# Four graph layers: mask and rows spread by TensorE, whole-group loads, norms per piece, and a new order on every engine

### What does this kernel compute?

```
x  = layernorm(x + attention0)   # softmax_masked((x W0) x^T * adj) x ; mask over the keys, from nodemask
x  = layernorm(x + layer1)       # adj (x W1) + b1
x  = layernorm(x + layer2)       # GRU cell; its input is [x_conv, x_nmp], its state is x
     # x_conv = relu(bn2(conv17(relu(bn1(conv1(x))))) + x), convolutions over the nodes
     # x_nmp  = A relu(x Wmsg^T + bmsg), A = exp(-|s_n - s_m|^2), s = x Wse^T + bse (3 wide)
x  = layernorm(x + layer3)       # relu(D^-1/2 adj D^-1/2 (x W3^T + b3))
```

### What does the change do?

The mask is loaded once as one row of 2,048 integers, compared with zero on one partition, and spread over the partitions by four matmuls with a row of ones; ScalarE takes them times 1e30. The bias rows are loaded as one row and spread in the same way. Each group's inputs come in one transfer, and the convolution's weights now stand right behind the first group's inputs and the matrices. The split weights are cut into ten pieces; VectorE takes the low parts of the first five, GpSimd of the other five. Norm statistics are finished per piece (two graphs in the first group of layers 0 and 1 and in the last group of layers 2 and 3), VectorE adds epsilon, and GpSimd begins with the power. The lists of stages of TensorE, ScalarE, VectorE and GpSimd are in a new order; their first parts are shown.

```diff
+U_ODD = U_CONV2 + 1
+PIECES = [(U_CONV1, 1, 1), (U_CONV2, 5, 2), (U_CONV2 + 10, 4, 2), (U_ODD, 4, 2), (U_ODD + 8, 4, 2),
+          (U_SUM, 4, 1), (U_SUM + 4, 4, 1), (U_IH_CONV, 3, 1), (U_IH_NMP, 3, 1), (U_HH, 3, 1)]
+CONV1, EVEN_A, EVEN_B, ODD_A, ODD_B, SUM_A, SUM_B, GATES_A, GATES_B, GATES_C = range(len(PIECES))
+FIRST_OF_SUMS = SUM_A
...
-        mask_in = sb("mask_in", [GRAPHS * P], I32)
+        mask_bits = w_lo[0:1, 0:GRAPHS * P]
+        rows_in = ctx.enter_context(nc.sbuf_tensor("rows_in", [1, 3 * P + SE], F32))
+        one_row = ctx.enter_context(nc.sbuf_tensor("one_row", [1, P], F32R))
+        mask_row = inputs[0:1, GROUPS - 1, :, :].rearrange("p k c -> p (k c)").bitcast(I32)
         deg = sb("deg", [GRAPHS])
         deg_safe = sb("deg_safe", [GRAPHS])
...
+        def mask_bank(g):
+
+            return (ps_2, ps_h, ps_n, ps_z)[g]
+
...
+        def units(tile, i):
+
+            first, count, step = PIECES[i]
+            return tile.rearrange("p (u c) -> p u c", c=P)[:, first:first + (count - 1) * step + 1:step]
+
+        def split_ready(eng, i):
+
+            eng.wait_ge(s_whi, i + 1)
+            if i < FIRST_OF_SUMS:
+                eng.wait_ge(s_wlo, i + 1)
+            else:
+                eng.wait_ge(s_wlo_pool, i - FIRST_OF_SUMS + 1)
 
         def free(eng, sema, value):
...
+            sp.dma_start(mask_row, mask_d).then_inc(s_mask_in, 16)
+            sp.dma_start(rows_in[:, :], rows_d).then_inc(s_rows_in, 16)
             sp.dma_start(w0[:, :], w0_d).then_inc(s_w0, 16)
-            load(XT, 0)
+            load(0)
+            sp.dma_start(matrices[:, 0:4 * P], matrices_d[:, 0:4 * P]).then_inc(s_matrices, 16)
+            sp.dma_start(staging[:, 0:U_IH_CONV * P], conv_d).then_inc(s_conv_w, 16)
             sp.dma_start(vecs[:, :], vecs_d).then_inc(s_vecs, 16)
...
+            sp.dma_start(staging[:, U_IH_CONV * P:U_SUM * P], gates_d).then_inc(s_gates_w, 16)
+            load(2)
+            sp.wait_ge(s_mask_bits, 1)
+            load(3)
 
 
...
+            def spread_mask(g):
+
+                if g == 0:
+                    pe.wait_ge(s_one_row, 1)
+                    pe.wait_ge(s_mask_bits, 1)
+                pe.matmul(mask_bank(g)[:, :], one_row[:, :], mask_bits[:, g * W:(g + 1) * W], start=True, stop=True).then_inc(s_maskps, 1)
+
+            def spread_rows():
+
+                pe.wait_ge(s_rows_in, 16)
+                pe.wait_ge(s_one_row, 1)
+                pe.wait_ge(s_mask, 1)
+                pe.matmul(mask_bank(0)[:, 0:3 * P + SE], one_row[:, :].bitcast(F32), rows_in[:, :], start=True, stop=True).then_inc(s_rowsps, 1)
+
...
+                if a == FRONT[2][0]:
+                    pe.wait_ge(s_mask, GROUPS)
                 pe.matmul(bank0(a)[:, cols(a, b)], w0[:, :], part(XT, a, b), start=True, stop=True).then_inc(s_interps, 1)
...
                 free(pe, s_res1, front(earlier(bank1, FRONT, a)))
+                if a == FRONT[1][0]:
+                    pe.wait_ge(s_mask, GROUPS)
...
-            interp(0, 2); interp(2, 4); scores(0, 2); scores(2, 4); turn_prob(0, 2); turn_prob(2, 4); attend(0, 2)
-            attend(2, 4); interp(4, 8); centred_weights(); scores(4, 8); aggregate(0, 2); aggregate(2, 4); weigh1(0, 2)
-            weigh1(2, 4); interp(8, 12); turn_prob(4, 8); attend(4, 8); turn_x2(0); scores(8, 12); conv1(0); message(0)
...
+            spread_mask(0); spread_mask(1); spread_mask(2); spread_rows(); spread_mask(3); interp(0, 2); interp(2, 4)
+            scores(0, 2); scores(2, 4); turn_prob(0, 2); attend(0, 2); turn_prob(2, 4); attend(2, 4); interp(4, 8)
+            aggregate(0, 2); aggregate(2, 4); weigh1(0, 2); weigh1(2, 4); scores(4, 8); interp(8, 12); turn_x2(0)
+            centred_weights(); scores(8, 12); turn_prob(4, 8); conv1(0); attend(4, 8); message(0); taps(0, 0, 4)
+            taps(0, 4, 6); turn_prob(8, 12); taps(0, 6, 10); attend(8, 12); turn_v(0); aggregate(4, 8); interp(12, 16)
...
             def high_parts(i):
...
+                if i == CONV1:
+                    act.wait_ge(s_conv_w, 16)
+                if i in (SUM_A, SUM_B):
+                    act.wait_ge(s_wsum, i - SUM_A + 1)
+                if i == GATES_A:
+                    act.wait_ge(s_gates_w, 16)
+                act.copy(units(w_hi, i), units(staging, i)).then_inc(s_whi, 1)
+
+            def take_mask(g):
+                act.wait_ge(s_maskps, g + 1)
+                act.mul(mask_add[:, g * W:(g + 1) * W], mask_bank(g)[:, :], MASKED).then_inc(s_mask, 1)
+
+            def take_rows():
+                act.wait_ge(s_rowsps, 1)
+                act.copy(rows[:, :], mask_bank(0)[:, 0:3 * P + SE]).then_inc(s_rows, 1)
 
...
-            take_inter(0, 2); take_inter(2, 4); exps(0, 2); exps(2, 4); take_probT(0, 2); take_probT(2, 4)
-            take_inter(4, 8); take_agg(0, 2); take_agg(2, 4); exps(4, 8); high_parts(0); high_parts(1); high_parts(2)
-            take_inter(8, 12); take_probT(4, 8); take_x2T(0); shift_x2T(0); take_h1(0); high_parts(3)
...
+            take_mask(0); take_mask(1); take_inter(0, 2); take_mask(2); take_inter(2, 4); exps(0, 2); take_probT(0, 2)
+            high_parts(CONV1); exps(2, 4); high_parts(EVEN_A); take_probT(2, 4); take_rows(); high_parts(EVEN_B)
+            high_parts(ODD_A); high_parts(ODD_B); take_mask(3); take_agg(0, 2); take_inter(4, 8); take_agg(2, 4)
+            take_inter(8, 12); take_x2T(0); exps(4, 8); take_probT(4, 8); shift_x2T(0); take_h1(0); exps(8, 12)
...
+            def low_parts(i):
+
+                dve.wait_ge(s_whi, i + 1)
+                if i == CONV1:
+                    dve.wait_ge(s_maskps, GROUPS)
+                dve.tensor_tensor(units(w_lo, i), units(staging, i), units(w_hi, i).bitcast(F32), ALU.subtract).then_inc(s_wlo, 1)
+
...
-            def moments(i, g):
-
-                lo = slot(i, g * Q)
...
+            def moments(i, a, b):
+
+                lo = slot(i, a)
+                c = slice(lo, lo + b - a)
+                dve.wait_ge(s_stats[i], pieces_to(i, b))
...
                 held()
-                for q in range(lo, lo + Q):
+                for q in range(lo, lo + b - a):
                     ins = dve.bn_aggr(mv[i][:, q, :], stats[i][:, q, :])
                 ins.then_inc(s_mv[i], 1)
+                dve.wait_ge(s_mv[i], pieces_to(i, b))
+                held()
+                dve.tensor_scalar(var[i][:, c], mv[i][:, c, 1], 4 * EPS if i == 2 else EPS, None, ALU.add).then_inc(s_var[i], 1)
...
+            def masked_keys():
+
+                dve.wait_ge(s_mask_in, 16)
+                dve.tensor_scalar(mask_bits, mask_row, 0, None, ALU.is_equal).then_inc(s_mask_bits, 1)
...
-            mask_terms(0, 2); mask_terms(2, 4); logits(0, 2); logits(2, 4); centre_matrix()
-            residual0(0, 2); residual0(2, 4)
-            moments(0, 0)
-            norm0(0, 2); norm0(2, 4); take_centred(); mask_terms(4, 8); logits(4, 8); residual1(0, 2); residual1(2, 4)
...
+            masked_keys(); centre_matrix(); logits(0, 2); logits(2, 4); degrees(0); low_parts(CONV1); residual0(0, 2)
+            low_parts(EVEN_A); residual0(2, 4); moments(0, 0, 2); moments(0, 2, 4); norm0(0, 2); norm0(2, 4)
+            low_parts(EVEN_B); residual1(0, 2); residual1(2, 4); moments(1, 0, 2); moments(1, 2, 4); norm1(0, 2)
+            norm1(2, 4); logits(4, 8); low_x2T(0); logits(8, 12); low_h1(0); take_emb(0); residual0(4, 8)
+            moments(0, 4, 8); low_parts(ODD_A); bias_msg(0); degrees(1); residual0(8, 12); take_centred(); sum_h1(0)
...
+            moments(3, 12, 14); moments(3, 14, 16); norm3(14, 16)
...
+            def root_norm(i, a, b):
+
+                lo, n = slot(i, a), pieces_to(i, b)
+                c = slice(lo, lo + b - a)
+                if a == 0:
+                    pool.wait_ge(s_ones, 5)
+                pool.wait_ge(s_var[i], n)
+                pool.tensor_tensor(rstd[i][:, c], var[i][:, c], half[:, 0:b - a], ALU.pow).then_inc(s_rstd[i], 1)
+                pool.wait_ge(s_mv[i], n)
                 held()
-                pool.tensor_scalar(var[i][:, c], mv[i][:, c, 1], 1.0, 4 * EPS if i == 2 else EPS, ALU.mult, ALU.add).then_inc(s_var[i], 1)
-                pool.tensor_scalar(minus_mean[i][:, c], mv[i][:, c, 0], -1.0, 0.0, ALU.mult, ALU.add)
-                pool.wait_ge(s_var[i], g + 1)
-                pool.tensor_tensor(rstd[i][:, c], var[i][:, c], half[:, 0:Q], ALU.pow).then_inc(s_rstd[i], 1)
-                pool.wait_ge(s_rstd[i], g + 1)
+                pool.tensor_scalar(minus_mean[i][:, c], mv[i][:, c, 0], -1.0, 0.0, ALU.mult, ALU.add).then_inc(s_mean[i], 1)
+                pool.wait_ge(s_rstd[i], n)
+                pool.wait_ge(s_mean[i], n)
                 pool.tensor_tensor(shift[i][:, c], minus_mean[i][:, c], rstd[i][:, c], ALU.mult).then_inc(s_shift[i], 1)
...
+            def scale_bias3(a, b):
+
+                c = slice(a % Q, a % Q + b - a)
+                pool.wait_ge(s_dm, 1)
+                pool.wait_ge(s_rstd[2], back(b))
```

(49 more changed lines are left out.)

179 lines of the change are left out of this document (62 added, 117 removed).

### Where does the old version spend its time?

The page is one execution under the profiler, slowest core; times in us unless marked ns, Lnnn a source line. Parts: engine busy times, 40 slices in busy tenths (PEclk is TensorE's granted clock), DMA queues, the critical chain, the costliest instruction groups (busy, mean ns, idle before and its releaser), DMA issues.

```text
span 158.3 us, 2604 instructions; the slowest of 8 cores (155.4 to 158.3 us)
## 1 busy us (share of the span) xinstructions
PE 123.6 (78%) x799; PEld 110.6 (70%) x799; DVE 94.3 (60%) x311; ACT 78.2 (49%) x179; POOL 82.4 (52%) x160
## 2 busy tenths in 40 slices
PE   0446278347799999999999999999999999972400
PEld 0344247236589899889999889998889899961400
DVE  0014655599865741939851688854469935795451
ACT  3006014904796145696164797434884167640602
POOL 6320060598589199244744278837348663324330
PEclk9999999995558999999999999999999999997555
DMA  1788779940000000000000000000001000100011
GB/s 37 130 182 165 254 251 336 367 188 4 2 0 2 0 0 4 0 0 0 6 0 0 0 0 4 0 0 0 6 0 68 0 2 4 66 0 0 0 66 66
DMA packets 3181, 8.75 MB, mean 55 GB/s; under 512 B 480, under 2 KB 992, under 8 KB 2656
## 3 DMA queue, kind: packets, MB, share of 16 engines
q1 hardware_dynamic: 3168, 8.60, 18.5%
HBM read 7.55 MB, written 1.05 MB: 54 GB/s over the span
## 4 chain that ended last, share of the span: by engine, by line
PE 60%; DVE 14%; DMA 8%; issue 6%; SPq 4%; ACT 3%; POOL 2%; ACTq 0%; DVEq 0%; POOLq 0%
DMA inputs<-in_inputs 8%; PE ps_n L355 5%; PE ps_n L357 5%; PE ps_n L356 5%; PE ps_r L355 4%; PE ps_r L357 4%; PE ps_r L356 4%; DVE x L794 4%; PE ps L462 2%; DVE gn L956 2%; PE ps L440 2%; DVE stats L776 2%; PE ps L404 2%; PE ps L397 2%; PE ps L371 2%
## 5 line engine op out<-in xcount | busy, mean ns | idle before, releaser
L1105 POOL TENSOR_SCALAR var<-mv 128x4 f32<-128x4 f32 x16 | 4.1, 254 | 37.9 <-DVE mv L786 37.5
L355 PE MATMUL ps_n<-h_hi,w_hi 128*128 128x256 f32 x72 | 22.2, 308 | 0.0
L356 PE MATMUL ps_n<-h_lo,w_hi 128*128 128x256 f32 x72 | 21.0, 292 | 0.0
L357 PE MATMUL ps_n<-h_hi,w_lo 128*128 128x256 f32 x72 | 21.0, 291 | 0.0
L725 ACT ACTIVATE x<-res,shift,rstd 128x128 f32<-128x128 f32 x38 | 15.7, 485 | 4.0 <-POOL shift L1110 4.0
L1108 POOL TENSOR_TENSOR rstd<-var,half 128x4 f32<-128x4 f32 x16 | 17.3, 1083 | 0.0
L356 PEld LDWEIGHTS ps_n<-h_lo,w_hi 128*128 128x128 f32 x72 | 14.2, 197 | 0.1
L357 PEld LDWEIGHTS ps_n<-h_hi,w_lo 128*128 128x128 f32 x72 | 14.2, 197 | 0.0
L355 PEld LDWEIGHTS ps_n<-h_hi,w_hi 128*128 128x128 f32 x72 | 14.1, 196 | 0.1
L1093 POOL TENSOR_TENSOR w_lo<-staging,w_hi 128x1152 fp32r<-128x1152 f32 (+2 forms) x5 | 10.4, 2094 | 1.3 <-ACT w_hi L603 1.3
L776 DVE BATCH_NORM_STATS2 stats<-res 128x6 f32<-128x128 f32 x48 | 10.7, 281 | 0.4
(11 more groups left out here) (250 smaller groups left out, 399.1 us busy)
## 6 DMA issues: line engine op xcount, KB each, us to landing
inputs<-in_inputs SPq DMA_DIRECT2D x3, 1024.0 KB, 19.0
staging<-in_conv SPq DMA_DIRECT2D x1, 1152.0 KB, 17.2
inputs<-in_inputs SPq DMA_DIRECT2D x4, 256.0 KB, 7.5
mask_in<-in_mask SPq DMA_DIRECT2D x4, 256.0 KB, 16.4
out<-x SPq DMA_DIRECT2D x3, 256.0 KB, 2.0
staging<-in_gates SPq DMA_DIRECT2D x1, 576.0 KB, 18.7
matrices<-in_matrices SPq DMA_DIRECT2D x1, 257.5 KB, 9.0
out<-x SPq DMA_DIRECT2D x2, 128.0 KB, 1.7
```

Of the source, the lines that this page charges most:

```text
L355: pe.matmul(ps, wh, hi, start=start, stop=False)
L356: pe.matmul(ps, wh, lo, start=False, stop=False)
L357: return pe.matmul(ps, wl, hi, start=False, stop=stop)
L1105: pool.tensor_scalar(var[i][:, c], mv[i][:, c, 1], 1.0, 4 * EPS if i == 2 else EPS, ALU.mult, ALU.add).then_inc(s_var[i], 1)
```

### What were the times without the change?

| what | us |
|---|---|
| median of 3 executions | 160.18 (158.84 to 160.39) |
| the profiled execution's own time | 160.12 |
| span of its slowest core, the one shown | 158.3 |
| spans of its cores | 155.4 to 158.3 |
| TensorE, VectorE busy in the span | 123.6, 94.3 |
| ScalarE, GpSimd busy in the span | 78.2, 82.4 |

### What happened to the run time?

Change in run time: -3.8%.

The changed kernel takes 153.52 us (median of 4 executions) where the kernel before takes 159.51 us beside it; the ratio is 0.9615, with a 95% interval of 0.9559 to 0.9671. In some executions the cores of one die get a lower clock and the time is some per cent longer (161.73 us in one of these four); such executions count in the medians, and the ratios are taken without them. A second comparison, with five executions of the changed kernel, gave 0.9584 (0.9556 to 0.9613). The profiled execution took 152.62 us, its slowest core spans 150.8 us, and the eight cores span 148.8 to 150.8 us.

What follows compares the result with a forecast made beforehand. TensorE's dense middle, from 50 to about 142 us, was taken as fixed, so only head and tail could change. The sum was 160.2 - 5.5 + 0.8, about 155.5 us; predicted 155.3 us, range 151.5 to 159.5.

Steps and rivals of the forecast that it cites:

- 5.5 us were forecast for the head: Start to dense part: about 4 us and another 3 us gained, about 1.5 us given back, net 5.5 us earlier.
- TensorE's middle can't get shorter: Dense part from 50 to about 142 us: matmuls stay the same in number, so its length can't fall.
- The layer 1 norm takes 5.61 us on VectorE because GpSimd works beside it, and the change takes about 4 us off the way: Head, first group: early low parts go to VectorE at other moments, about 4 us off the path to the convolution.
- Norms per pair and the order between the two norms give 3 us: Head, 22.4 to 31.0 us: norms per pair, and next group's logits no longer ahead of the residual, gain another 3 us.
- The 1 MB transfer and the residual behind the weights' low part give back 1.5 us: Head: first scores need 1 MB instead of 256 KB, first residual waits behind a low part; about 1.5 us lost.
- Two powers in a row in the tail cost 0.8 us: Tail, layers 2 and 3: 1.03 us power becomes two of 0.71 us; later pair waits, near 0.8 us lost in all.
- No gain from the clock: Clock at 0.56 between 40 and 50 us: no gain counted, since the spell may only move.

### Why was the prediction right in sum and wrong in two steps?

Forecast were 155.3 us and a gain of 4.9 us (the terms add up to 155.5; nothing is given for the other 0.2); measured were 153.5 us and gains of 6.0 and, in a second comparison, 6.6 us. The time lies in the range given. Two of its terms were off, both the same way, and the range, 8 us wide, took them in: 5.5 us were forecast for the head, where the traces show 6.7, and a loss of 0.8 us for the tail, where they show a gain of 0.9.

The main cause of the gain: TensorE's dense part, which is full in both kernels and as long in both (85.8 and 86.2 us from the first to the last product of the 17 taps), begins 6.7 us earlier, at 36.95 us in place of 43.64 (means over the cores). The trace puts this in two places of the first group: 3.8 us because the layer 1 norm takes 1.8 us from its start to its end in place of 5.6, and 2.9 us because it starts 6.5 us after the layer 0 norm in place of 9.4. The largest share that the runs isolate is GpSimd's long subtractions beside VectorE in the first group: while one runs, some operations of VectorE end only with it (this is called the hold here). With only the early low parts put back on GpSimd in the changed kernel, the ratio to the kernel before went from 0.958 to 0.979, 3.3 us of 159.4, and the first tap came 2.9 to 3.5 us later. With only the convolution's weights loaded behind the second group's inputs again, the ratio was 0.976, 2.9 us. The two were not undone together; as the low parts can't be taken before the weights are there, I don't add them.

Step by step:

- "TensorE's middle can't get shorter": right. It is 0.4 us longer, with 609 products in place of 605. (The slices of the page before show nine tenths until 138.5 us, not until 142; no term hangs on it.)
- "The layer 1 norm takes 5.61 us on VectorE because GpSimd works beside it, and the change takes about 4 us off the way": right in place and size (3.8 us, mean of the cores), but the term doesn't stand by itself. In the kernel before, a wait that kept GpSimd away from this norm brought it down to 1.11 us and made the kernel 1.1% slower, since later operations were held instead (1.64, 2.28 and 2.56 us in place of 0.67, 0.39 and 0.41), the last of them just ahead of the operation that the first tap waits for. Moving the same low parts to VectorE in the old order gave 0.999. The same move was worth 3.3 us only in the new order, where the first three low parts lie between VectorE's operations of layers 0 and 1, ahead of the logits and the norm (0.29, 0.81 and 1.22 us, from 15.1, 17.3 and 22.6 us). So the cost of a held engine is that of all of GpSimd's long work beside the way, and it is taken off only where that work finds a place off the way.
- "Norms per pair and the order between the two norms give 3 us": right in size for the start of the layer 1 norm (3.15 us earlier, 2.9 of it between the norms), but this doesn't add to the 4 us. The order does most of it: with the second group's scores and logits ahead of the first group's aggregation and residual again, the stretch between the norms was 9.05 us in place of 6.5 to 6.7. Yet the ratio was then 0.9605, no difference that can be told. With the first group's norms taken whole it was 0.968 in place of 0.958 (1.6 us), and that was mostly the hold again: a power of four columns takes 0.3 us more than one of two, while the tap sums, which could now begin beside the layer 1 norm, stretched it to 3.03 us. And with low parts, pairs and scores all undone the ratio was 0.976, no worse than with the low parts alone. The two terms name different stretches of the trace, but what they are worth in time they largely share.
- "The 1 MB transfer and the residual behind the weights' low part give back 1.5 us": nothing came of it, and this is the term of the head that was mis-sized most. The first scores' products did begin 3 us later (5.8 and 8.9 us), but the mask had held the logits, and those began only 0.7 us later (11.2 and 11.9 us). VectorE takes the first low part in an idle moment (0.29 us from 15.07 us), and the first residual starts at 16.3 us on the cores shown, as before. The first layer 0 norm starts 0.3 us earlier. The first weights land in time for ScalarE at 14.7 us, between two exponentials.
- "Two powers in a row in the tail cost 0.8 us": wrong in sign. The stretch from the last tap to the end became 0.9 us shorter, and with the last group's norms taken whole again it was 0.9 us longer and the ratio 0.966 in place of 0.958 to 0.962 (0.7 to 1.2 us). The sum looked at the second pair alone. In layer 3 the first pair's power begins 0.8 us earlier, ScalarE begins to write that pair while the second power runs, and its store is issued 0.9 us earlier; the second pair is written 0.1 us later than before, as the prediction has it in kind, but its store still goes out earlier. In the kernel before, both pairs waited for the power of four columns, and the pair whose store goes out first was written last (ScalarE from 154.80 us, VectorE's pair from 154.53). In layer 2 the pairs cost nothing and gave nothing: the last statistics are ready 21.9 and 21.8 us after the last tap.
- "No gain from the clock": it stands, though the spells were cut. On the cores shown the spell around the start of the dense part, at the lower level (1.2 GHz, half of full speed), lasted 13.7 us before and 3.4 us after. Over the eight cores the clock stood at that level for 16.1 us ahead of the first tap and 3.1 us in the dense part before, and for 10.7 and 0.0 us after. The cores of one execution show that the head doesn't go by it: before, two cores with 8.8 and 9.5 us of it had their first tap at 42.6 and 44.7 us, and one with 19.8 us at 43.0; of the changed kernel's second execution three cores had none and started at 37.4 to 38.1 us, the other five, with 2.8 to 13.7 us, at 36.5 to 38.3. In the dense part it did cost something: before, the cores with 4.0 to 4.9 us of it there needed 86.2 to 86.6 us, those with 1.4 to 2.4 us 85.3 to 85.4. The changed kernel has none there and still needs 86.2, so that gain of about 1 us was used up by other work; what took it is not shown.

The hold itself fits what the Trainium skill says (SBUF — State Buffer, "Who interferes with whom"): the two engines share one pair of ports, and the one that comes second is blocked until the other's instruction ends. This case's traces agree in both directions. VectorE's 0.28 us minimum took 1.34 us behind a GpSimd addition of 1.31 us, and GpSimd's variance of 0.19 us took 1.35 us behind a VectorE subtraction of 1.36 us.

What stays open: with the low parts, the pairs of the first group and the order of the scores all undone, a gain of 2.4% (3.8 us) over the kernel before is left. In that run's trace 0.8 us of it is the tail, and the first tap came at 40.8 us in place of 43.6. This rest of the head belongs to the loads, the mask spread by TensorE, GpSimd's pieces of half the length and the rest of the new order, which weren't tried one by one, but for the place of the weights' load.

### What carries over to other kernels?

When VectorE's operations are held by GpSimd's, don't price the held one: count GpSimd's long work along the whole way, and look for a place where it, or the same work on VectorE, meets nothing. Delaying it made this kernel 1.1% slower, moving it within the old order changed nothing, and the same move in the new order, with the weights loaded early, was worth 2%. Where a chain through another engine splits into two pieces, price both pieces and what each releases: here the second pair was written 0.1 us later and the kernel still ended 0.9 us sooner. And a stretch that gets shorter in the trace is not yet time gained: the order of the scores moved a norm by over 2 us and the time by nothing that can be told.

### What did the hardware show that I had not expected?

- The hold works against GpSimd as well: a variance of four columns took 1.35 us in place of 0.19 beside VectorE's subtraction of 1,152 columns (1.36 us), and this put off the norm that it feeds.
- It doesn't meet every operation of VectorE. Beside a GpSimd subtraction, an operation with one of its inputs in PSUM (the residual, 1.13 us for four) and the norm statistics (0.87 us for four) kept their time, while those with two inputs in SBUF and the norm's scaling were held.
- A mask row of 8 KB on one partition was ready 1.8 us after its issue, and four matmuls spread it by about 8 us; the broadcast of the first 2 KB to 128 partitions, issued at 2.57 us, let VectorE begin at 11.28 us, behind the first input transfers. How much of that is the broadcast and how much the transfers ahead of it, no run here takes apart, and the early mask alone gained nothing: the first logits, which then waited for the inputs, began at 11.2 us before and at 11.9 us after (means over the cores).
